# One denominator row per head, inverted as 128x32 and spread by way of memory

### What is the reference?

```python
w = jax.nn.softmax(scores, axis=-1)          # 2 x 16 x 1024 x 1024, causal
v = jnp.einsum('bhsl,hld->bhsd', c, Wuv)
oh = jnp.einsum('bhst,bhtd->bhsd', w, v)
...
out = o @ Wo.T + bo
```

### Which lines change?

Only one of the 32 equal denominator rows of each head is kept. It is copied as 32 partitions of 32 numbers, so that an item's four heads make one 128x32 tile (`few`), which one reciprocal inverts (`invert`). The result is written to DRAM (`gather`) and read back with each head's 1024 numbers repeated on its 32 partitions (`spread`). The products are made on whole halves of 512 columns instead of pieces of 256. The divisions of an item move later: both halves are now two items behind, one after the early maxima of the second half item, one after its late maxima; both high parts are made in the second half item, ahead of steps 5 and 9. The last item's inversion and spread lie in the projection.

```diff
@@ -728,8 +728,6 @@
 
 HP = 2
 NI = B * KC
-CUT = 2
-PIECE = QC // CUT
 STEPS = [(c, tb) for c in range(NH) for tb in range(4 * c + 4)]
 NSTEP = len(STEPS)
 S1_UNITS = [[(q, 0, a) for q in range(4) for a in range(HP)],
@@ -815,10 +813,12 @@
             def result(i, p):
 
                 sp.wait_ge(s_od, item_base(i, p, NH) + NH)
-                for r, dst in enumerate((q_all, k_all)):
-                    for a in range(HP):
-                        sp.dma_start(dst[64 * p + HD * a:64 * p + HD * a + HD, i, :],
-                                     res[p][64 * a + HD * r:64 * a + HD * r + HD, :]).then_inc(s_res[p], 16)
+                for a in range(HP):
+                    sp.dma_start(q_all[64 * p + HD * a:64 * p + HD * a + HD, i, :],
+                                 res[p][64 * a:64 * a + HD, :]).then_inc(s_res[p], 16)
+                    sp.dma_start(ld.few[64 * p + HD * a:64 * p + HD * a + HD, i % 2, :],
+                                 res[p][64 * a + HD:64 * a + HD + 1, :].rearrange("o (b t) -> o b t", t=S // HD)
+                                 ).then_inc(s_res[p], 16)
 
             stack(0, 0)
             stack(0, 1)
@@ -826,10 +826,16 @@
                 for p in range(2):
                     sp.wait_ge(s_s2, item_base(i, p, N_S2) - N_S2)
                     stack(i, p)
+                    if p == 1 and i >= 2:
+                        ld.spread(sp, i - 2)
                     result(i - 1, p)
+                    if p == 0 and i >= 2:
+                        ld.gather(sp, i - 2)
             for p in range(2):
                 sp.wait_ge(s_st[p], NI * 16 * DMAS)
             ld.load(sp)
+            ld.gather(sp, NI - 2)
+            ld.spread(sp, NI - 2)
             for p in range(2):
                 result(NI - 1, p)
             sp.wait_ge(s_s2, NI * 2 * N_S2)
@@ -891,8 +897,6 @@
                     select(i, 0, s)
                     if not last and s < 10:
                         low(i + 1, k_all, kh, kl, s - 8)
-                if i >= 2:
-                    ld.low_part(nc.gpsimd, i - 2, 1)
                 for s in range(4):
                     select(i, 1, s)
                 if not last:
@@ -900,8 +904,9 @@
                     values(i + 1, 0)
                 for s in range(8, NSTEP):
                     select(i, 1, s)
-                if i >= 1:
-                    ld.low_part(nc.gpsimd, i - 1, 0)
+                if i >= 2:
+                    ld.low_part(nc.gpsimd, i - 2, 0)
+                    ld.low_part(nc.gpsimd, i - 2, 1)
 
             body(0, True, False)
             for i in range(1, NI - 1):
@@ -1025,10 +1030,8 @@
             def item(i, p, prev, nxt):
                 for s, (c, tb) in enumerate(STEPS):
                     at = max(0, tb * P - c * QC)
-                    if s == 9 and p == 0 and i >= 2:
-                        ld.high_part(nc.scalar, i - 2, 1)
-                    if s == 9 and p == 1 and i >= 1:
-                        ld.high_part(nc.scalar, i - 1, 0)
+                    if s in (5, 9) and p == 1 and i >= 2:
+                        ld.high_part(nc.scalar, i - 2, s // 9)
                     if s >= PTS or prev is not None:
                         act.wait_ge(s_pv, item_base(i, p, NSTEP) + s - PTS + 1)
                     for a in range(HP):
@@ -1110,19 +1113,22 @@
             def body(i, last):
                 for it, nxt in (((i, 0), (i, 1)), ((i, 1), None if last else (i + 1, 0))):
                     maxima(*it, N_AHEAD, N_S1)
-                    if it[1] == 0 and i >= 2:
+                    if it[1] == 1 and i >= 2:
                         ld.share(nc.vector, i - 2, 1)
-                    if it[1] == 1 and i >= 1:
-                        ld.share(nc.vector, i - 1, 0)
                     if nxt is not None:
                         maxima(*nxt, 0, N_AHEAD)
+                    if it[1] == 0 and i >= 1:
+                        ld.invert(nc.vector, i - 1)
+                    if it[1] == 0 and i >= 2:
+                        ld.share(nc.vector, i - 2, 0)
 
             body(0, False)
             for i in range(1, NI - 1):
                 body(i, False)
             body(NI - 1, True)
             ld.split(nc.vector)
-            ld.share(nc.vector, NI - 2, 1)
+            for c in range(NH):
+                ld.share(nc.vector, NI - 2, c)
 
 
 
@@ -1131,7 +1137,9 @@
 
     def __init__(self, t, name, layer, d_Wo, d_bo, x, x_src, o, o_lo, o_hi, den):
         self.o, self.o_lo, self.o_hi, self.den = o, o_lo, o_hi, den
-        self.s_inv, self.s_div, self.s_ohi, self.s_olo, *self.s_res = t.s_share[layer]
+        self.s_inv, self.s_div, self.s_ohi, self.s_olo, self.s_far, self.s_near, *self.s_res = t.s_share[layer]
+        self.few = t.at(f"{name}_few", [P, 2, S // HD], F32, 180.5)
+        self.d_inv = t.d_inv[layer]
         self.wo = t.at(f"{name}_wo", [P, KC, D], F32, 128)
         self.wo_lo = t.at(f"{name}_wo_lo", [P, KC, D], FR, 128)
         self.wo_hi = t.at(f"{name}_wo_hi", [P, KC, D], FR, 136)
@@ -1153,20 +1161,28 @@
         dve.tensor_tensor(self.wo_lo[:, :, :], self.wo[:, :, :], self.wo_hi[:, :, :].bitcast(F32),
                           ALU.subtract).then_inc(self.s_wlo, 1)
 
-    def share(self, dve, i, c):
+    def invert(self, dve, i):
         for p in range(2):
             dve.wait_ge(self.s_res[p], (i + 1) * 64)
-        for u in range(CUT):
-            part = slice(c * QC + u * PIECE, c * QC + (u + 1) * PIECE)
-            dve.reciprocal(self.den[:, i, part], self.den[:, i, part]).then_inc(self.s_inv, 1)
-        for u in range(CUT):
-            part = slice(c * QC + u * PIECE, c * QC + (u + 1) * PIECE)
-            dve.wait_ge(self.s_inv, (i * NH + c) * CUT + u + 1)
-            dve.tensor_tensor(self.o[:, i, part], self.o[:, i, part], self.den[:, i, part],
-                              ALU.mult).then_inc(self.s_div, 1)
+        dve.reciprocal(self.few[:, i % 2, :], self.few[:, i % 2, :]).then_inc(self.s_inv, 1)
+
+    def gather(self, sp, i):
+        sp.wait_ge(self.s_inv, i + 1)
+        sp.dma_start(self.d_inv[i, :, :], self.few[:, i % 2, :]).then_inc(self.s_far, 16)
+
+    def spread(self, sp, i):
+        sp.wait_ge(self.s_far, (i + 1) * 16)
+        for a in range(HG):
+            src = self.d_inv[i, HD * a:HD * a + HD, :].rearrange("b t -> (b t)").rearrange("(o n) -> o n", o=1)
+            sp.dma_start(self.den[HD * a:HD * a + HD, i, :], src.broadcast_to([HD, S])).then_inc(self.s_near, 16)
+
+    def share(self, dve, i, c):
+        dve.wait_ge(self.s_near, (i + 1) * 16 * HG)
+        part = slice(c * QC, (c + 1) * QC)
+        dve.tensor_tensor(self.o[:, i, part], self.o[:, i, part], self.den[:, i, part], ALU.mult).then_inc(self.s_div, 1)
 
     def high_part(self, act, i, c):
-        act.wait_ge(self.s_div, (i * NH + c + 1) * CUT)
+        act.wait_ge(self.s_div, i * NH + c + 1)
         part = slice(c * QC, (c + 1) * QC)
         act.activation(self.o_hi[:, i, part], self.o[:, i, part], ACT.Copy).then_inc(self.s_ohi, 1)
 
@@ -1193,7 +1209,9 @@
         @block.sync
         def _(sp):
             sp.dma_start(bo[:, :], ld.d_bo.rearrange("(o n) -> o n", o=1).broadcast_to([P, D])).then_inc(s_b, 16)
-            sp.wait_ge(ld.s_div, NI * NH * CUT)
+            ld.gather(sp, NI - 1)
+            ld.spread(sp, NI - 1)
+            sp.wait_ge(ld.s_div, NI * NH)
             if prefetch is not None:
                 prefetch(sp)
             if late is not None:
@@ -1207,7 +1225,7 @@
                 b, q = divmod(n, QB)
                 if n == 0:
                     pe.wait_ge(ld.s_wlo, 1)
-                    pe.wait_ge(ld.s_olo, (NI - 1) * NH - 1)
+                    pe.wait_ge(ld.s_olo, (NI - 2) * NH)
                 if b == B - 1 and q % 4 == 0:
                     pe.wait_ge(ld.s_olo, (NI - 1) * NH + q // 4 + 1)
                 if n >= len(RING):
@@ -1227,6 +1245,7 @@
 
         @block.vector
         def _(dve):
+            ld.invert(nc.vector, NI - 1)
             wide = t.vb[:, :].unsqueeze(2).broadcast_to([P, KC, P])
             nc.vector.tensor_copy(vbb_hi[:, :, :], wide).then_inc(s_vbb, 1)
             dve.wait_ge(s_vbb, 1)
@@ -1236,8 +1255,8 @@
             nc.vector.tensor_tensor(shift[:, :], psum[4][:, :], bo[:, :], ALU.add).then_inc(s_shift, 1)
             dve.wait_ge(s_shift, 1)
             for n in range(NT):
-                if n in (1, 3):
-                    ld.share(nc.vector, NI - 1, n // 2)
+                if n in (3, 4):
+                    ld.share(nc.vector, NI - 1, n - 3)
                 dve.wait_ge(s_ps, n + 1)
                 if n >= TMPS:
                     dve.wait_ge(s_add, n - TMPS + 1)
@@ -1255,16 +1274,17 @@
 
         @block.scalar
         def _(act):
-            ld.high_part(nc.scalar, NI - 2, 1)
-            for c in range(NH):
-                ld.high_part(nc.scalar, NI - 1, c)
+            for i in range(NI - 2, NI):
+                for c in range(NH):
+                    ld.high_part(nc.scalar, i, c)
 
         @block.gpsimd
```

(10 more changed lines are left out.)

### What does the profiler show before the change?

One profiled execution on the slowest core, in us unless ns is written; L12 is line 12 of the kernel. 1 busy time (PEld: TensorE's weight loads), 2 busy tenths in 40 slices (PEclk: granted clock), 3 DMA queues, 4 the chain that ended last, 5 costly groups with the idle time before them and its releaser, 6 DMA issues. The chain is left out here.

```text
span 2166.3 us, 26155 instructions
## 1 busy us (share of the span) xinstructions
PE 1919.6 (89%) x8776; PEld 1332.7 (62%) x8776; DVE 1250.5 (58%) x2679; ACT 799.1 (37%) x1524; POOL 475.8 (22%) x624
## 2 busy tenths in 40 slices
PE   6978999999865999669979999999859999999996
PEld 4564544545655777437855554544738888888885
DVE  5565677777685444365335677777654444544443
ACT  2144556555152555232005556566042121221110
POOL 0002233442322333100002334331401111111111
PEclk9987999999986999889988999999989999999998
DMA  7103334334452566771022443342430000000002
GB/s 290 44 12 87 79 88 102 84 80 105 167 204 102 189 213 205 284 293 36 1 50 48 103 93 78 88 105 71 170 136 1 30 30 30 15 15 29 30 1 78
DMA packets 67244, 209.21 MB, mean 97 GB/s; under 512 B 13744, under 2 KB 14384, under 8 KB 62256
## 3 DMA queue, kind: packets, MB, share of 16 engines
q1 hardware_dynamic: 60880, 187.18, 28.5%
q0 software_dynamic: 6240, 20.45, 2.9%
HBM read 105.09 MB, written 35.39 MB: 65 GB/s over the span
## 5 line engine op out<-in xcount | busy, mean ns | idle before, releaser
L1037 ACT ACTIVATE at_pt<-bank 128x512 f32<-128x512 f32 (+3 forms) x768 | 324.6, 496 | 240.2 <-PE bank L964 239.4
L1073 DVE CUSTOM_DVE_ANT_0 bank<-bank,neg_row 128x128 f32<-128x128 f32 (+3 forms) x512 | 242.1, 513 | 160.9 <-PE bank L929 160.6
L929 PE MATMUL bank<-at_ks,at_qs 96*128 96x512 f32 (+3 forms) x768 | 266.0, 389 | 52.9 <-DMA at_ks<-at_kh 32.4
L954 PE MATMUL bank<-at_pt,at_ve 128*64 128x512 f32 (+3 forms) x1536 | 295.0, 506 | 0.0
L964 PE MATMUL bank<-at_qs,at_ks 128*128 128x512 f32 (+3 forms) x768 | 269.9, 391 | 28.2 <-ACT at_pt L1037 25.6
L964 PEld LDWEIGHTS bank<-at_qs,at_ks 128*128 128x128 f32 x768 | 141.2, 194 | 173.6 <-issue 75.3
L863 POOL TENSOR_SCALAR_AFFINE_SELECT at_pt<-at_pt 128x256 f32<-128x256 f32 x256 | 104.1, 406 | 521.4 <-ACT at_pt L1037 519.3
L929 PEld LDWEIGHTS bank<-at_ks,at_qs 96*128 96x128 f32 x768 | 149.3, 199 | 104.1 <-issue 32.7
L1882 PE MATMUL bank<-h_l1b_hi,ffn_whi 128*128 128x512 f32 x512 | 200.0, 391 | 9.8 <-DVE h_l1b_lo L2010 9.8
L1882 PE MATMUL bank<-h_l1b_lo,ffn_whi 128*128 128x512 f32 x512 | 199.9, 390 | 0.0
L1882 PE MATMUL bank<-h_l1b_hi,ffn_wlo 128*128 128x512 f32 x512 | 199.7, 390 | 0.0
(11 more groups left out here) (315 smaller groups left out, 3452.8 us busy)
## 6 DMA issues: line engine op xcount, KB each, us to landing
moe_wo<-in_L_ffn_wo SPq DMA_DIRECT2D x39, 512.0 KB, 4.1
at_qs<-at_qh SPq DMA_DIRECT2D x128, 128.0 KB, 2.3
at_ks<-at_kh SPq DMA_DIRECT2D x128, 128.0 KB, 2.3
wmod<-in_L_wmod SPq DMA_DIRECT2D x12, 1024.0 KB, 11.6
at_ks<-at_kl SPq DMA_DIRECT2D x64, 128.0 KB, 2.3
at_qs<-at_ql SPq DMA_DIRECT2D x64, 128.0 KB, 2.3
k_l<-at_res SPq DMA_DIRECT2D x64, 128.0 KB, 2.4
moe_wi<-in_L_ffn_wi SPq DMA_DIRECT2D x8, 1024.0 KB, 7.9
```

Of the source, the lines that this page charges most:

```text
L929: nc.tensor.matmul(bank(n, u)[:, 0:cols], qs[n % 2][0:3 * HD, a, q * P:(q + 1) * P], ks[n % 2][0:3 * HD, a, c * QC:c * QC + cols], start=T ...
L954: mm = nc.tensor.matmul(POD[c][64 * a:64 * a + 64, at:QC], ve[p][:, tb, a, :], pt[s % PTS][:, a, at:QC], start=(tb == 0), stop=(tb == 4 * ...
L1037: nc.scalar.activation(pt[s % PTS][:, a, at:QC], PS2[u % 3][:, at:QC], ACT.Exp).then_inc(s_exp, 1)
L1073: nc.vector.tensor_tensor_reduce(out=here, in0=here, in1=t.neg_row[:, QC - n:QC], scale=-1.0, scalar=3e38, op0=ALU.add, op1=ALU.min, accum ...
```

### What were the times without the change?

| what | us |
|---|---|
| time, median of 3 (range) | 2170.91 (2170.59 to 2171.13) |
| profiled execution: its own time / span | 2168.07 / 2166.3 |
| PE (TensorE matmul) busy in the span | 1919.6 (89%) |
| DVE (VectorE) busy | 1250.5 (58%) |
| ACT (ScalarE) busy | 799.1 (37%) |
| POOL (GpSimd) busy | 475.8 (22%) |
| reciprocals L1161, 64 of 128x256 | 107.4 (1719 ns each) |
| window 160 to 561, attention of layer 0: PE / DVE / ACT busy | 358.03 / 282.88 / 222.51 |
| window 561 to 618, its projection: PE / DVE busy | 48.60 / 44.75 |
| window 1125 to 1526, attention of layer 1: PE / DVE / ACT busy | 360.35 / 281.77 / 223.37 |
| window 1526 to 1584, its projection: PE / DVE busy | 52.97 / 42.01 |
| mean granted TensorE clock of the span | 0.943 |

### What did the forecast say?

The prediction took TensorE to bound both attention stages: 2170.9 us before, less 5.6 us of waits behind VectorE's bursts, plus 1 us for ScalarE, gives 2166.3 us, range 2162 to 2171.

### Did it help?

Change in run time: -0.55%.

The kernel after took 2157.44 us (median of 5 runs, 2154.81 to 2162.11), against 2170.91 us before. The ratio of the two is 0.9945, with a 95% interval of 0.9928 to 0.9961: faster by about 12 us, and clear of noise. (The ratio is that of the means of all runs, 2158.0 and 2170.0 us; the medians lie 13.5 us apart.) The span of the profiled execution fell from 2166.3 to 2155.3 us.

A forecast was written before the change was run, and what follows sets the result against it.

The forecast's parts named there:

- VectorE's 107.4 us of reciprocals: In both attentions: 64 reciprocals take 107.4 us of VectorE, almost none on the path; they cost only where TensorE waits.
- the waits behind the bursts: Score matmul's waits for VectorE's masked maxima, both layers: 10.7 us in 30 waits, of which 5.1 us stay.
- So the bursts are worth at most 10.7 - 5.1 = 5.6 us: In both attentions: taking away VectorE's runs of two reciprocals and two products saves at most 5.6 us of TensorE waits.
- The burst that the prediction quoted: In an attention item: two reciprocals of 3.36 us and two products of 1.53 us, then a TensorE wait of 0.46 us.
- the added work of ScalarE: Both high halves made inside the second head pair's item, one ahead of step 5: taken as 1 us in all.
- the inverse has time to go through memory: In the attentions: the denominators' way through memory has more than an item's time, about 23 us, and should delay nothing.
- the projection gains nothing: In the projection: VectorE drops some 7 us of reciprocals, but its last tile already waited 0.25 us for TensorE.
- the estimated 0.21 us: One 128x32 reciprocal per item on VectorE, taken as an eighth of the 1719 ns of a 128x256 one.

### Why was the prediction wrong?

The main cause of the gain is that TensorE no longer stands still for a late VectorE inside the attentions, and is therefore no longer set to half its clock. From their first steady scores to the first matmul of the output projection the two attentions took 736.9 us before and 724.9 us after. Of these 12.0 us, 5.6 us are the waits themselves, and 7.0 us are five stretches of 3.4 us at a granted clock of 0.50, four of them right behind long waits for VectorE. Waits for ScalarE gave 0.6 us back: 5.6 + 7.0 - 0.6 = 12.0 us. The division by the profile's busy and idle times is nearly the same: 6.9 us less busy for the same matmuls, 5.1 us less idle.

Point by point:

- That VectorE's 107.4 us of reciprocals only count where TensorE waits for VectorE: right. With 52 reciprocals of 128x256 put back into the kernel after, and no products behind them, it took 2158.62 us, 0.9959 of the kernel before in the same set of runs, where the kernel after has 0.9945.
- That the waits behind the bursts (two reciprocals and two products in a row on VectorE) were worth 5.6 us: right. They fell from 10.7 to 5.1 us.
- The step that failed is "So the bursts are worth at most 10.7 - 5.1 = 5.6 us". It priced a wait by its length alone and left out the clock behind it. A wait of 1.15 us in the kernel before cost 1.00 us in its own half item (the 23 us that TensorE spends on two heads), and four times out of five it cost another 1.3 to 1.5 us in the next, where the clock was halved. The sum lacked this term, 7.0 us. A kernel with the new way of the denominators and twelve bursts of 5.5 us made of reciprocals alone took 2180.91 us, against 2167.88 us for the kernel before in the same set; its attentions took 23.0 us more than those of the kernel after, half of it waits (11.2 us) and half of it clock (11.6 us behind eight of the twelve waits).
- The burst that the prediction quoted, products of 1.53 us and a wait of 0.46 us, was a middling one. It did not enter the sum, but it hid what a long wait does. Where GpSimd's copies fell on the two products they took 2.2 us, and the wait was 1.15 to 1.20 us. With reciprocals but no products nothing was lost; with two products put back behind them, eight such waits and seven halved stretches arose and the kernel took 2177.03 us.
- That the added work of ScalarE costs about 1 us: right in size, by another path. The waits for ScalarE grew by 0.6 us. In the steady half items the new copies cost nothing; in the last half item of each attention the stretch around them took 2.95 us instead of 2.48 us, 0.9 us in both.
- That the inverse has time to go through memory: right. Its spread took 2.8 us to land, and nothing in the attentions waited for it. It wasn't what brought the gain either: the kernel before with its reciprocals left out and the old copies kept took 2155.37 us, 0.9946 of the kernel before.
- That the projection gains nothing: right, 53.1 us against 53.3 us in layer 0, 54.3 us against 54.0 us in layer 1.
- The reciprocal of 128x32 took 0.35 us, not the estimated 0.21 us; it lay in a gap and cost nothing.

With the missing term the forecast would have been 2166.3 - 7.0 = 2159.3 us, inside the runs measured (2154.81 to 2162.11 us).

One thing stays open: which waits are followed by a halved clock. Of waits for VectorE of 0.86 to 1.27 us, four of five were in the kernel before, eight of twelve with the long bursts of reciprocals, and seven of eight with reciprocals and products: 19 of 25. Twice a halved stretch came with no such wait, in the kernel before and in the one without reciprocals, both at the same place of layer 1, behind waits of about 0.4 us for a DMA and 0.17 us for VectorE. The choice differs from one kernel to the next and may be a part of the spread of several us between the runs of one kernel, which wasn't tested.

### What carries over to other kernels?

When an engine is far from full and still feeds TensorE, ask not for its busy share but for its longest uninterrupted burst against the slack at that place: here a burst of 4.4 us would have been free, and one of 5.5 us cost more than its lateness. Price a wait of TensorE in two terms, its length and the clock behind it, and read the granted clock in windows just behind each long wait. The mean granted clock of the whole span, 0.943 both before and after, shows nothing of it. Look at the worst row of a group, not at one that lies near its mean, above all where GpSimd may run at the same time.

### What did the runs show of the hardware?

- A standstill of TensorE of 0.86 to 1.27 us, between matmuls that otherwise ran at the 2.4 GHz level, was followed by 3.4 us or more at the 1.2 GHz level in 19 of 25 cases. One such stretch of 3.4 us cost 1.3 to 1.5 us, less than the 1.7 us that half the speed for 3.4 us would give.
- Where bursts were put back together with products, two of the seven halved stretches lasted 6.8 us; they cost 2.7 and 2.8 us.
- A VectorE product of 128x256 from two SBUF tiles took 1.25 us instead of 0.36 us when GpSimd copied 128x1024 at the same time.
- A reciprocal took 1719 ns for 256 columns and 347 ns for 32; a straight line through the two gives an estimate of 6.1 ns for each column and some 150 ns besides. One of 80 columns took 593 ns, a little under the 641 ns of that line.
